# A graph layer and a routed feed-forward on one core: one VectorE and GpSimd split of the hidden tiles moved, expert loops written out

## The chip, the core and the metric

The kernel runs on one core of one Trainium2 chip. A core has five engines that run their own instruction streams and meet only through semaphores: TensorE (PE), VectorE (DVE), ScalarE (ACT), GpSimd (POOL) and SyncE (SP, which here only issues DMAs). The metric is the device time of one execution in microseconds. Three runs of the kernel before gave 443.09, 443.64 and 443.69 us; the median is 443.64 us.

## The reference

`x` has 16 batches of 512 tokens of 256 numbers (8192 tokens), `adj` is 512 x 512, and there are eight experts with hidden width 512.

```
def gnn(x, adj, W, b):                      # x is layernormed by the caller
    mi = x @ W[:, :256].T ; mj = x @ W[:, 256:].T
    deg = adj.sum(axis=1)
    return deg * (mi + b) + einsum('ij,bjo->bio', adj, mj)

def ffn(x, W1, b1, W2, b2, Wg, bg):         # x is layernormed by the caller
    idx = argmax(x @ Wg + bg)               # one expert per token
    for e in range(8):
        h = relu(x @ W1[e] + b1[e])
        out = where(idx == e, h @ W2[e] + b2[e], out)

x = x + gnn(layernorm(x), adj, ...)
x = x + ffn(layernorm(x), ...)
```

## The kernel before

**Arithmetic.** Every float32 factor is split into a high part, which TensorE can multiply in one pass, and a low part, the rest. A product is then high x high + high x low + low x high, so each low part has to be made by a subtraction on an engine before TensorE needs it.

**First phase.** Sixteen batches go through the graph layer (`proj_j`, `proj_i` at L474 to L492, `agg` at L503). Behind each batch DVE adds TensorE's sum to the rows (`add_x1`, L829), takes the statistics, and chooses each token's expert (`choose`, `count_chosen`, `shift2`, `find_slots`, L847 to L892); TensorE ranks the tokens of a batch by expert (`ranks`, L523). POOL adds `mi` to `x` (`add_mi`, L1205, two halves of a batch), computes the inverse deviations (`scale1`, `scale2`, L1189 and L1201), and scatters every row with an indirect DMA into the region of its expert in DRAM (`scatter_rows`, L1213, four DMAs a batch). `add_x1` for the last two tiles of a batch waits for the second half of `add_mi`. What POOL does at the end of the phase is written out by hand from L1236 on.

**Second phase.** Each expert's rows are read back in tiles of 256 tokens through a ring of eight (`load_tile`, L373, on SP). There are 36 such tiles here. The first three belong to expert 0 and are written out by hand, mixed into the end of the first phase; the other 33 are run by loops whose trip counts are known only on the chip. For a tile `g` TensorE does 24 products for the first layer, in four chunks of the hidden width (`first_layer`, L586), the four transposes of tile `g + 1` (`transpose_rows`, L577), and 24 products of the second layer, chunk by chunk (`second_layer`, L597).

The other engines, for the same tile:

- ACT evicts each hidden chunk through Relu to `hr`, and for chunks 0 and 1 once more as the high part `hh` (`hidden`, L758); then the high part of the transposed rows `zt_h`, the normalised rows `zn` of tile `g + 2`, and a quarter of the next expert's weights as high part (`split_quarter`, L688).
- DVE makes the low parts `hl_` of chunks 0, 1 and 2 (L971), the high parts of chunks 2 and 3 (L967), the low part `zt_l` (L958), a quarter of the next expert's weights as low part (L953, for the first four tiles of experts 1 to 6), copies the token numbers (`tok`, L990) and writes `y` out of PSUM (`finish_tile`, L987).
- POOL makes the low part `hl_` of chunk 3 (L1265), which TensorE waits for with `s_hl3`, then the residual and bias `res` (L1270), the token numbers `tok_early` (L1275), and scatters `y` in two indirect DMAs (`store_tile`, L1246). DVE cannot write `y` before `tok_early` is done, and POOL cannot start the scatters before `y`.

**Order.** No scheduler is at work: each engine runs the text of its block in order. The loops over experts run over four pairs of experts. At the head of a pair every engine loads a word from SBUF with `tiles_of` (L274), which holds the tile counts of both experts and the number of tiles before them; DVE packs the four words in `make_table` (L1025) with the help of the table `earlier` that POOL writes at the start. Two inner loops over tiles follow, one for the even expert with the weights in `ew_h0`, `ew_l0` and one for the odd expert with its weights in the buffers of `xt_hi`, `xt_lo`.

Of the kernel before, what the change touches and what calls it, by code (L numbers as in the profile page):

```python
# [24 lines left out]
def moe_gnn_kernel(nc, x, x_t, adj_t, gnn_w, gnn_b, gnn_b_cols, w1, b1_cols, w2, b2, wg_cols, bg, out):  # L25
# [25 lines left out]
    with ExitStack() as ctx:  # L51
# [70 lines left out]
        table_f = sb("table_f", [P, 2, E])  # L122
        earlier = sb("earlier", [P, E, E])
        tiles_earlier = sb("tiles_earlier", [P, E, E])
# [7 lines left out]
        assert T // TILE + E < FIELD  # L132
        pair_f = sb("pair_f", [P, E // 2])
        pair_words = sb("pair_words", [P, E // 2], I32)
# [61 lines left out]
        CONSTS = 9 + X1S  # L196
# [52 lines left out]
        s_base = sem("tiles_before_steps")  # L249
# [10 lines left out]
        s_hl, s_hl3 = sem("hidden_low"), sem("hidden_low_of_the_last_chunk")  # L260
# [61 lines left out]
        def _(sp):  # L322
# [74 lines left out]
            with sp.Fori(0, E // 2) as pair:  # L397
                counts = tiles_of(sp, pair)
                for i in range(2):
                    e = 2 * pair + i  # L400
                    tiles, base = counts[i]
                    sp.wait_ge(s_fill, 16 * (e + 2))
                    hold(sp)
                    for parity in range(2):
                        sp.wait_ge(s_sc[parity], 16 * NT * B // 2)
                    first_row = sp.value_load(table_i[0:1, 3, bass.ds(e, 1)], min_val=0, max_val=(E - 1) * CAP + EARLY * TILE)
                    with sp.Fori(0, tiles) as n:
                        load_tile(EARLY + base + n, sp.snap((first_row + n * TILE).with_bounds(min_val=0, max_val=E * CAP - TILE)))
# [4 lines left out]
            for n in range(2):  # L413
                load_tile(EARLY + total + n, 0)
# [894 lines left out]
```

## Time and profile before

| What | Value |
|---|---|
| median of three runs | 443.64 us |
| the profiled execution | 442.65 us |
| its span, first to last instruction | 440.8 us |
| mean granted TensorE clock | 0.99 of full speed |
| PE busy | 415.8 us (94%) |
| PE weight loads busy | 401.4 us (91%) |
| DVE busy | 321.4 us (73%) |
| POOL busy | 312.5 us (71%) |
| ACT busy | 250.9 us (57%) |
| DMA | 57.78 MB, mean 131 GB/s |

All durations come from the profiled execution. The span runs from the first instruction to the last; the time of that execution is 1.85 us longer. An engine counts as busy only while a compute instruction runs on it; register, branch and semaphore instructions do not count, nor do those that issue DMAs on SP and ACT. POOL's indirect DMAs do count, because POOL makes their descriptors. The chain of waits is followed backwards from the last instruction, so it names one possible path. The first phase ends near 175 us, the loops over the experts run from about 219 us to about 430 us.

### The profile page before, as it was taken

The numbers are of one execution on the slowest core, as the hardware profiler recorded it, in microseconds if no ns is written. First come the engines' busy times: TensorE is split into PE (matmuls) and PEld (weight loads), VectorE is DVE, ScalarE is ACT, GpSimd is POOL, SyncE is SP. The second block draws the span as 40 slices with busy tenths as digits, with TensorE's granted clock in tenths as the row PEclk, the third lists the DMA queues.
The fourth block names the chain that finished last, engine by engine and source line by source line (L and its number), as shares of the span: only waits on it lengthen the run. The fifth ranks groups of instructions, "written<-read, shape, count | busy, mean of one in ns | idle before, by whom it ended". The sixth has DMA issues, their size and how long they took to land.

```text
span 440.8 us, 12121 instructions
## 1 busy us (share of the span) xinstructions
PE 415.8 (94%) x3386; PEld 401.4 (91%) x3387; DVE 321.4 (73%) x839; ACT 250.9 (57%) x607; POOL 312.5 (71%) x351
## 2 busy tenths in 40 slices
PE   9899999999999999969899899999899998999990
PEld 6699999999999999959799899999899998999990
DVE  5759888888888888887766677667567686576550
ACT  5854444444455554444667567666666755765670
POOL 6265888888888888766367667677677767667762
PEclk9999999999999999998999999999999999999997
DMA  7972444444444441244435364252252522221110
GB/s 251 347 252 98 145 145 144 145 145 146 145 145 146 145 143 51 95 151 169 144 118 187 103 217 129 80 168 96 87 172 91 177 66 102 73 79 49 46 48 4
DMA packets 40479, 57.78 MB, mean 131 GB/s; under 512 B 4734, under 2 KB 29182, under 8 KB 40448
## 3 DMA queue, kind: packets, MB, share of 16 engines
q1 hardware_dynamic: 29536, 35.22, 25.3%
q0 software_dynamic: 6624, 16.92, 10.1%
q10 hardware_dynamic: 4288, 5.25, 3.6%
q8 instruction: 16, 0.26, 0.3%
q14 instruction: 15, 0.12, 0.1%
HBM read 38.07 MB, written 20.62 MB: 133 GB/s over the span
## 4 chain that ended last, share of the span: by engine, by line
PE 37%; POOL 26%; issue 15%; DMA 7%; DVE 6%; POOLq 5%; SPq 1%; ACT 0%; DVEq 0%; ACTq 0%
PE ao_ps L519 12%; PE pi_ps L498 10%; PE pj_ps L498 10%; POOL res L1270 9%; POOL out L1176 7%; DMA rt<-expert_rows 5%; POOL hl_ L1265 4%; POOL tok_early L1275 3%; DVE y L993 2%; PE ao_ps L515 2%; POOL expert_rows L1219 2%; POOLq L1262 1%; DMA out<-y,tok 1%; POOLq L1270 1%; PE zt_ps L426 1%
## 5 line engine op out<-in xcount | busy, mean ns | idle before, releaser
L1176 POOL DMA_INDIRECT out<-y,tok x72 | 75.3, 1046 | 65.0 <-DVE y L993 52.8
L1219 POOL DMA_INDIRECT expert_rows<-x,slot_i x64 | 68.8, 1074 | 21.0 <-issue 16.4
L761 ACT ACTIVATE hr<-pj_ps,b_t 128x256 f32<-128x256 f32 x72 | 34.2, 475 | 74.1 <-PE pj_ps L593 72.4
L675 ACT ACTIVATE mj_h<-pj_ps,rs 128x264 fp32r<-128x264 f32 x64 | 30.7, 481 | 65.6 <-PE pj_ps L498 64.0
L971 DVE TENSOR_TENSOR hl_<-hr,hh 128x256 fp32r<-128x256 f32 x108 | 46.0, 427 | 28.2 <-ACT hh L764 25.4
L519 PE MATMUL ao_ps<-mj_h,adj_h 128*128 128x264 f32 x256 | 64.8, 284 | 0.0
L519 PE MATMUL ao_ps<-mj_l,adj_h 128*128 128x264 f32 x256 | 64.8, 284 | 0.0
L1211 POOL TENSOR_TENSOR x<-xin,mi 128x528 f32<-128x528 f32 x32 | 44.7, 1397 | 12.0 <-ACT xin L686 11.9
L519 PEld LDWEIGHTS ao_ps<-mj_l,adj_h 128*128 128x128 f32 x256 | 48.2, 188 | 0.0
L519 PEld LDWEIGHTS ao_ps<-mj_h,adj_h 128*128 128x128 f32 x256 | 48.2, 188 | 0.0
L607 PE MATMUL ao_ps<-ew_h,hh 128*128 128x256 f32 x152 | 45.5, 299 | 1.9 <-POOL hl_ L1265 1.1
L751 ACT ACTIVATE zn<-rt 128x256 f32 (+1 forms) x76 | 41.3, 597 | 3.0 <-DMA rt<-expert_rows 3.0
L607 PE MATMUL ao_ps<-ew_l,hh 128*128 128x256 f32 x152 | 42.7, 281 | 0.0
L607 PE MATMUL ao_ps<-ew_h,hl_ 128*128 128x256 f32 x152 | 42.7, 281 | 0.0
L1270 POOL TENSOR_TENSOR res<-rt,b_sb 128x512 f32 x33 | 42.7, 1293 | 0.0
L607 PE MATMUL ao_ps<-xt_hi,hh 128*128 128x256 f32 x136 | 40.6, 298 | 0.8 <-POOL hl_ L1265 0.8
L684 ACT ACTIVATE mi<-pi_ps,ds 128x264 f32<-128x264 f32 x64 | 30.8, 481 | 16.2 <-PE pi_ps L498 16.2
L607 PE MATMUL ao_ps<-xt_lo,hh 128*128 128x256 f32 x136 | 38.1, 280 | 0.0
L607 PE MATMUL ao_ps<-xt_hi,hl_ 128*128 128x256 f32 x136 | 38.1, 280 | 0.0
L761 ACT ACTIVATE hr<-pi_ps,b_t 128x256 f32<-128x256 f32 x72 | 34.7, 483 | 5.2 <-PE pi_ps L593 3.7
L498 PE MATMUL pj_ps<-gw_h,xt_hi 128*128 128x264 f32 x128 | 37.1, 290 | 0.6 <-DVE mj_l L826 0.6
L498 PE MATMUL pi_ps<-gw_h,xt_hi 128*128 128x272 f32 x128 | 37.0, 289 | 0.4 <-ACT xin L686 0.4
(194 smaller groups left out, 1383.9 us busy)
## 6 DMA issues: line engine op xcount, KB each, us to landing
rt<-expert_rows SPq DMA_DIRECT2D x38, 260.0 KB
xt<-x_t SPq DMA_DIRECT2D x16, 512.0 KB, 4.7
xin<-x SPq DMA_DIRECT2D x16, 512.0 KB, 3.7
stage<-L_ffn_W ACTq DMA_DIRECT2D x10, 512.0 KB
stage<-L_ffn_W SPq DMA_DIRECT2D x6, 512.0 KB
expert_rows<-filling SPq DMA_DIRECT2D x9, 260.0 KB, 2.9
out<-y,tok POOLq DMA_INDIRECT x72
stage<-adj_t SPq DMA_DIRECT2D x2, 512.0 KB, 7.6
```

The lines of the kernel that those rows point to most:

```text
L498: m = pe.matmul(bank, xpart[b % 2][:, d, tokens], gw[:, first + d, 0:width], start=(k == 0), stop=(k == 3 * KD - 1))
L519: m = pe.matmul(bank, (adj_h, adj_l)[a][:, j, tokens], mj[b % 2][:, j, :], start=False, stop=(j == NT - 1 and a == parts[-1] and mj is mj_l))
L607: m = pe.matmul(y_ps[t], hid[:, c, t * P:(t + 1) * P], w[:, c, :], start=(c == 0 and hid is hh and k == 0), stop=(c == KH - 1 and hid is hl_))
L675: act.activation(mj_h[b % 2][:, t, :], pj_ps[t % 2][:, 0:GX], ACT.Identity, scale=rs1[b % 2][:, t:t + 1]).then_inc(s_mjh, 1)
L684: act.activation(mi[b % 2][:, t, :], pi_ps[t % 2][:, 0:GX], ACT.Identity, scale=ds1[b % 2][:, t:t + 1]).then_inc(s_mi, 1)
L751: act.activation(zn[:, t, :], row[:, 0:D], ACT.Identity, scale=row[:, D + 1:D + 2], bias=row[:, D + 2:D + 3]).then_inc(s_zn, 1)
L761: act.activation(hr[:, c, :], h_ps[c], ACT.Relu, bias=b1_t[:, bass.ds(e * KH + c, 1)]).then_inc(s_hr, 1)
L971: dve.tensor_tensor(hl_[:, c, :], hr[:, c, :], hh[:, c, :].bitcast(F32), ALU.subtract).then_inc(s_hl, 1)
L1176: pool.indirect_dma_start(out=out_rows, out_offset=bass.IndirectOffsetOnAxis(ap=tokens.bitcast(U32), axis=0), in_=values, in_offset=None, ...
L1211: pool.tensor_tensor(x1[b % X1S][:, ts, 0:GX], xin[b % XINS][:, ts, :], mi[b % 2][:, ts, :], ALU.add).then_inc(s_q, 1)
L1219: pool.indirect_dma_start(out=rows, out_offset=bass.IndirectOffsetOnAxis(ap=slot_i[b % 2][:, t:t + 1].bitcast(U32), axis=0), in_=x1[b % X1 ...
L1270: pool.tensor_tensor(res[:], rt[:, bass.ds(g % RING, 1), :, 0:D].rearrange("p a t d -> p (a t) d"), b2_sb[:, bass.ds(e * D, D)].unsqueeze( ...
```

## The change

Four things change.

- DVE makes the low part of all four hidden chunks in the loops, as it already did in the three tiles written out; POOL no longer has that instruction. POOL's `res` now waits until all four low parts are done.
- The loops over pairs of experts are gone. The eight experts are written out one behind the other, each with its own loop over tiles. The expert's number is a constant there, so the slices of biases and weights have constant addresses, and tests that only the first or last expert needed are decided when the program is built. The counts of four experts stand in one word. ACT, DVE, POOL and SP read a word ahead of expert 0 and of expert 4; TensorE reads both words ahead of the transposes of tile 3. The number of tiles before an expert is summed up by each engine in registers.
- DVE packs the words with two instructions fewer, and POOL no longer writes `earlier`.
- At the end of the first phase POOL does the second half of `add_mi` of the last batch (batch 15) before the four scatters of batch 13 and before `scale2` of batch 14, rather than behind them, and `scale2` of batch 14 comes after one of these scatters rather than after two.

```diff
-        def tiles_of(engine, pair):
-            word = engine.value_load(pair_words[0:1, bass.ds(pair, 1)], min_val=1, max_val=FIELD ** 3 - 1)
-            most = T // TILE
-            tiles = [engine.snap((word % FIELD).with_bounds(min_val=1, max_val=most)),
-                     engine.snap((word // FIELD % FIELD).with_bounds(min_val=1, max_val=most))]
-            before = engine.snap((word // FIELD ** 2).with_bounds(min_val=0, max_val=most + E - 2))
-            return [(tiles[0], before), (tiles[1], engine.snap((before + tiles[0]).with_bounds(min_val=1, max_val=most + E - 1)))]
+        def tiles_of(engine, n):
+            word = engine.value_load(words[0:1, n:n + 1], min_val=1, max_val=FIELD ** WORD - 1)
+            return [engine.snap((word // FIELD ** j % FIELD).with_bounds(min_val=1, max_val=T // TILE + 1)) for j in range(WORD)]
+        def behind(engine, base, tiles):
+            return engine.snap((base + tiles).with_bounds(min_val=1, max_val=EARLY + T // TILE + E))
...
             def second_layer(g, i, chunks=range(KH)):
                 pe.wait_ge(s_y, TH * (g + 1))
                 for c in chunks:
-                    if c < KH - 1:
-                        pe.wait_ge(s_hl, (KH - 1) * g + c + 1)
-                    else:
-                        pe.wait_ge(s_hl3, g + 1)
+                    pe.wait_ge(s_hl, KH * g + c + 1)
...
             def all_experts():
                 pe.wait_ge(s_table, TABLE)
+                counts = [tiles for n in range(E // WORD) for tiles in tiles_of(pe, n)]
                 transpose_rows(EARLY)
-                with pe.Fori(0, E // 2) as pair:
-                    counts = tiles_of(pe, pair)
-                    for i in range(2):
-                        e = 2 * pair + i
-                        tiles, base = counts[i]
-                        pe.wait_ge(s_ewl, QUARTERS * e + QUARTERS // 2)
-                        hold(pe)
-                        with pe.Fori(0, tiles) as n:
-                            ffn(EARLY + base + n, e, i)
+                base = EARLY
+                for e in range(E):
+                    pe.wait_ge(s_ewl, QUARTERS * e + QUARTERS // 2)
+                    with pe.Fori(0, counts[e]) as n:
+                        ffn(base + n, e, e % 2)
+                    base = behind(pe, base, counts[e])
...
             def hidden_parts(g, chunks):
                 for c in chunks:
                     dve.wait_ge(s_hr, KH * g + c + 1)
...
-                    if c < KH - 1:
-                        if c >= HALF_H:
-                            dve.wait_ge(s_hh, (KH - HALF_H) * g + c - HALF_H + 1)
-                        dve.tensor_tensor(hl_[:, c, :], hr[:, c, :], hh[:, c, :].bitcast(F32),
-                                          ALU.subtract).then_inc(s_hl, 1)
+                        dve.wait_ge(s_hh, (KH - HALF_H) * g + c - HALF_H + 1)
+                    dve.tensor_tensor(hl_[:, c, :], hr[:, c, :], hh[:, c, :].bitcast(F32),
+                                      ALU.subtract).then_inc(s_hl, 1)
...
-            scatter_rows(B - 3, range(HALF))
+            add_mi(B - 1, 1)
+            scatter_rows(B - 3, range(1))
             scale2(B - 2)
-            scatter_rows(B - 3, range(HALF, NT))
-            add_mi(B - 1, 1)
+            scatter_rows(B - 3, range(1, NT))
             scatter_rows(B - 2, range(1))
             scale2(B - 1)
             scatter_rows(B - 2, range(1, NT))
...
-                    with pool.Fori(0, tiles) as n:
-                        g = EARLY + base + n
-                        pool.wait_ge(s_hh, (KH - HALF_H) * (g + 1))
-                        pool.tensor_tensor(hl_[:, KH - 1, :], hr[:, KH - 1, :], hh[:, KH - 1, :].bitcast(F32),
-                                           ALU.subtract).then_inc(s_hl3, 1)
-                        pool.wait_ge(s_rt, 16 * (g + 2))
+                with pool.Fori(0, tiles) as n:
+                    g = base + n
+                    pool.wait_ge(s_hl, KH * (g + 1))
+                    pool.wait_ge(s_rt, 16 * (g + 2))
```

The order of POOL's instructions at the end of the first phase, before (`x1_3` in L1211 is the last batch, `x1_1` with `slot_i1` is batch 13, `x1_2` in L1203 is batch 14):

```order
L1211 TENSOR_TENSOR x1_3<-xin0,mi1 128x2x264
L1219 DMA expert_rows<-x1_1,slot_i1 69632x260 x2
L1203 TENSOR_TENSOR x1_2<-ve2,minus_half 128x4
L1219 DMA expert_rows<-x1_1,slot_i1 69632x260 x2
L1211 TENSOR_TENSOR x1_3<-xin0,mi1 128x2x264
```

And the same place now:

```order
L1196 TENSOR_TENSOR x1_3<-xin0,mi1 128x2x264 x2
L1204 DMA expert_rows<-x1_1,slot_i1 69632x260
L1188 TENSOR_TENSOR x1_2<-ve2,minus_half 128x4
L1204 DMA expert_rows<-x1_1,slot_i1 69632x260 x3
```

The second addition of batch 15 has moved up past four scatters and one small power; the power has moved behind the addition and ahead of one scatter.

DVE's instructions for one tile of the loop that splits weights, before, from the third hidden chunk on:

```order
L967 CAST hh<-hr 128x256
L971 TENSOR_TENSOR hl_<-hr,hh 128x256
L963 REGISTER_ALU
L967 CAST hh<-hr 128x256
L957 REGISTER_ALU
L958 TENSOR_TENSOR zt_l<-zt_ps,zt_h 128x512
```

And now:

```order
L964 CAST hh<-hr 128x256
L966 TENSOR_TENSOR hl_<-hr,hh 128x256
L960 REGISTER_ALU
L964 CAST hh<-hr 128x256
L966 TENSOR_TENSOR hl_<-hr,hh 128x256
L954 REGISTER_ALU
L955 TENSOR_TENSOR zt_l<-zt_ps,zt_h 128x512
```

One subtraction has come in between the last high part and `zt_l`; the rest of the tile stands as it did.

POOL's instructions for one tile of the loop, before:

```order
L1265 TENSOR_TENSOR hl_<-hr,hh 128x256
L1267 ISA
L1270 ISA x2
L1270 TENSOR_TENSOR res<-rt,b2_sb 128x512
L1275 ISA
L1275 COPY tok_early<-rt 128x2
L1248 REGISTER_ALU
L1176 DMA out<-y,tok 8192x256
L1248 REGISTER_ALU
L1176 DMA out<-y,tok 8192x256
```

And now:

```order
L1251 REGISTER_ALU
L1253 ISA
L1253 TENSOR_TENSOR res<-rt,b2_sb 128x512
L1258 ISA
L1258 COPY tok_early<-rt 128x2
L1233 REGISTER_ALU
L1161 DMA out<-y,tok 8192x256
L1233 REGISTER_ALU
L1161 DMA out<-y,tok 8192x256
```

The subtraction is gone from POOL and nothing has taken its place.

## Rows read from the trace of the kernel before

**Rows 1.** The page: shares of the chain of waits by engine.

```profile
PE 37%; POOL 26%; issue 15%; DMA 7%; DVE 6%; POOLq 5%; SPq 1%; ACT 0%; DVEq 0%; ACTq 0%
```

**Rows 2.** Waits, 219 to 440 us: engine line, waited for, us, times, longest.

```profile
PEld ao_ps L607 <- POOL hl_ L1265: 5.6, 17, 1.0
PEld pj_ps L593 <- issue: 4.3, 5, 1.3
DVE hl_ L971 <- ACT hh L764: 24.7, 49, 1.9
```

**Rows 3.** Timeline, PE, starts of transposes: start, us, engine line op out<-in.

```profile
220.53 0.38 PE L583 MATMUL zt_ps<-ident,zn 128*128 128x128 f32 x2
...
226.67 0.38 PE L583 MATMUL zt_ps<-ident,zn 128*128 128x128 f32 x2
...
232.80 0.27 PE L583 MATMUL zt_ps<-ident,zn 128*128 128x128 f32 x1
...
245.33 0.27 PE L583 MATMUL zt_ps<-ident,zn 128*128 128x128 f32 x1
...
252.97 0.27 PE L583 MATMUL zt_ps<-ident,zn 128*128 128x128 f32 x1
...
271.68 0.27 PE L583 MATMUL zt_ps<-ident,zn 128*128 128x128 f32 x1
...
278.11 0.27 PE L583 MATMUL zt_ps<-ident,zn 128*128 128x128 f32 x1
...
427.29 0.38 PE L583 MATMUL zt_ps<-ident,zn 128*128 128x128 f32 x2
```

**Rows 4.** Timeline, POOL, one tile of expert 2 (with weights split).

```profile
271.32 1.00 POOL L1176 DMA_INDIRECT out<-y,tok  x1 [1.41 <-DVE y L993]
272.62 1.12 POOL L1176 DMA_INDIRECT out<-y,tok  x1 [0.30 <-issue]
273.76 0.75 POOL L1265 TENSOR_TENSOR hl_<-hr,hh 128x256 fp32r<-128x256 f32 x1
274.45 1.28 POOL L1270 TENSOR_TENSOR res<-rt,b_sb 128x512 f32 x1
275.67 0.67 POOL L1275 COPY tok_early<-rt 128x2 int32 x1
```

**Rows 5.** Timeline, DVE, that tile and a later one.

```profile
274.75 1.54 DVE L953 TENSOR_TENSOR xt_lo<-stage,xt_hi  x1 [1.06 <-ACT xt_hi L693]
...
285.39 0.43 DVE L971 TENSOR_TENSOR hl_<-hr,hh 128x256 fp32r<-128x256 f32 x1
285.74 0.35 DVE L967 CAST hh<-hr 128x256 fp32r<-128x256 f32 x1
286.23 0.69 DVE L958 TENSOR_TENSOR zt_l<-zt_ps,zt_h 128x512 fp32r<-128x512 f32 x1
287.92 0.78 DVE L953 TENSOR_TENSOR ew_l<-stage,ew_h  x1 [1.00 <-ACT ew_h L693]
...
288.86 0.75 DVE L993 TENSOR_TENSOR y<-ao_ps,res 128x256 f32<-128x256 f32 x2
```

**Rows 6.** Timeline of three engines, end of the first phase.

```profile
183.80 0.17 ACT L686 ACTIVATE xin<-pi_ps 128x8 f32<-128x8 f32 x1
...
186.06 1.05 POOL L1203 TENSOR_TENSOR x<-ve,minus_half 128x4 f32<-128x4 f32 x1
...
189.62 1.32 POOL L1211 TENSOR_TENSOR x<-xin,mi 128x528 f32<-128x528 f32 x1
...
188.95 2.03 DVE L884 TENSOR_TENSOR seen<-seen,added 128x8 bf16<-128x8 bf16 x1
...
191.45 0.39 PE L515 MATMUL ao_ps<-gb_rows,deg_w 128*128 128x264 f32 x1 [1.67 <-DVE x L832]
```

**Rows 7.** Timeline of DVE and PE, ahead of the loops.

```profile
217.41 0.68 DVE L958 TENSOR_TENSOR zt_l<-zt_ps,zt_h 128x512 fp32r<-128x512 f32 x1
...
218.14 0.38 PE L593 MATMUL pj_ps<-zt_l,ew_h 128*128 128x256 f32 x1 [1.24 <-DVE zt_l L958]
```

**Rows 8.** DMA queues, 210 to 441 us: queue, kind, packets, MB, share.

```profile
q8 instruction: 3, 0.05, 0.1%
q14 instruction: 2, 0.02, 0.0%
```

More of the change, by code:

```diff
@@ L121, in moe_gnn_kernel @@
         big_i = sb("big_i", [1, 1], I32)
[L122 to L124 removed]
+        tiles_f = sb("tiles_f", [P, E])
         table_i = sb("table_i", [P, 4, E], I32)
@@ L396, in _ @@
             sp.wait_ge(s_table, TABLE)
[L397 to L411 removed]
+            base = EARLY
+            for e in range(E):
+                if e % WORD == 0:
+                    counts = tiles_of(sp, e // WORD)
+                tiles = counts[e % WORD]
+                sp.wait_ge(s_fill, 16 * (e + 2))
+                for parity in range(2):
+                    sp.wait_ge(s_sc[parity], 16 * NT * B // 2)
+                first_row = sp.value_load(table_i[0:1, 3, e:e + 1], min_val=0, max_val=(E - 1) * CAP + EARLY * TILE)
+                with sp.Fori(0, tiles) as n:
+                    load_tile(base + n, sp.snap((first_row + n * TILE).with_bounds(min_val=0, max_val=E * CAP - TILE)))
+                if e < E - 1:
+                    fill_behind(e + 1)
+                base = behind(sp, base, tiles)
             for n in range(2):
[L414 to L415 removed]
+                load_tile(base + n, 0)
+            sp.wait_ge(s_rt, 16 * (base + 3))
             hold(sp)
[L417 removed]
+            sp.wait_ge(s_out, 16 * TH * (base + 1))
             hold(sp)
@@ L1119, in _ @@
             dve.wait_ge(s_table, TABLE)
-            with dve.Fori(0, E // 2) as pair:
-                counts = tiles_of(dve, pair)
-                for i in range(2):
-                    e = 2 * pair + i
-                    tiles, base = counts[i]
-                    more = QUARTERS * ((e + 1) // E) if i else QUARTERS * ((E - e) // E)
-                    with dve.Fori(0, tiles) as n:
-                        g = EARLY + base + n
-                        hidden_parts(g, range(KH))
-                        low_transposed(g + 1)
-                        with dve.If(n + more < QUARTERS):
+            base = EARLY
+            for e in range(E):
+                if e % WORD == 0:
+                    counts = tiles_of(dve, e // WORD)
+                tiles = counts[e % WORD]
+                i = e % 2
+                splits = 1 <= e < E - 1
+                with dve.Fori(0, tiles) as n:
+                    g = base + n
+                    hidden_parts(g, range(KH))
+                    low_transposed(g + 1)
+                    if splits:
+                        with dve.If(n < QUARTERS):
                             split_quarter(e + 1, 1 - i, n)
-                        finish_tile(g)
-                    with dve.If(tiles + more < QUARTERS):
+                    finish_tile(g)
+                if splits:
+                    with dve.If(tiles < QUARTERS):
                         for k in range(1, QUARTERS):
@@ L1136, in _ @@
                                 split_quarter(e + 1, 1 - i, k)
+                base = behind(dve, base, tiles)
         @block.gpsimd
@@ new lines, in _ @@
+            base = EARLY
+            for e in range(E):
+                if e % WORD == 0:
+                    counts = tiles_of(pool, e // WORD)
+                tiles = counts[e % WORD]
+                with pool.Fori(0, tiles) as n:
+                    g = base + n
+                    pool.wait_ge(s_hl, KH * (g + 1))
+                    pool.wait_ge(s_rt, 16 * (g + 2))
+                    pool.wait_ge(s_y, TH * (g + 1))
+                    hold(pool)
+                    pool.tensor_tensor(res[:], rt[:, bass.ds(g % RING, 1), :, 0:D].rearrange("p a t d -> p (a t) d"),
+                                       b2_sb[:, e * D:(e + 1) * D].unsqueeze(1).to_broadcast([P, TH, D]),
+                                       ALU.add).then_inc(s_free, 1)
+                    pool.wait_ge(s_tok, g + 1)
+                    hold(pool)
+                    pool.tensor_copy(tok_early[:].unsqueeze(2), rt[:, bass.ds(g % RING, 1), :, D:D + 1].rearrange("p a t d -> p (a t) d").bitcast(I32)).then_inc(s_free, 1)
+                    pool.wait_ge(s_tok, g + 2)
+                    store_tile(g)
+                base = behind(pool, base, tiles)
```

108 lines of the change are left out of this document (39 added, 69 removed).

## Prediction, made before the changed kernel ran

> **What bounds the kernel now.** I read the page's chain of waits first. PE has 37% of it and POOL 26% [rows 1], though PE is busy 94% of the span and POOL 71%. So TensorE sets most of the time, and somewhere POOL stands in its way. The waits of the stretch from 219 to 440 us say where: weight loads of the second layer waited 17 times for POOL's `hl_`, 5.6 us in total, and first-layer loads waited 4.3 us, five times, for nothing that the profile shows [rows 2]. Then I took the start of PE's transposes as the mark of a tile. There are 33 marks, so 32 intervals, from 220.53 to 427.29 us: 206.76 us, or 6.46 us a tile [rows 3]. An early tile of expert 1 takes 232.80 - 226.67 = 6.13 us and shows no wait. A tile of expert 2 takes 278.11 - 271.68 = 6.43 us. A tile that holds the head of a pair takes 252.97 - 245.33 = 7.64 us. If all 32 ran at 6.13 us they would take 196.2 us, so 10.6 us is there to be had in the loops.
>
> Why 6.43: POOL's own round is exactly that long. From the first scatter at 271.32 to the end of `tok_early` at 276.34 it works with small gaps (1.00, 0.30, 1.12, 0.75, 1.28, 0.67 us), 5.02 us, and then it sits 1.41 us until DVE has written the first half of `y` and the next scatter is under way [rows 4]. 5.02 + 1.41 = 6.43. POOL's round closes on itself, and PE follows it.
>
> **POOL without the subtraction.** `hl_` starts at 273.76 and `res` at 274.45 [rows 4], so 0.69 us leaves the round: 6.43 - 0.69 = 5.74 us, below PE's 6.13. What is late next is TensorE itself. POOL then waits for data, 0.39 us a tile, and the lag that had built up over an expert's tiles does not build up.
>
> **DVE with the fourth subtraction.** It adds one instruction of 0.43 us a tile, 33 times 0.43 = 14.2 us of busy time [rows 5]. Where it goes decides the matter. The last high part ends at 286.09, so the new low part runs to about 286.55, `zt_l` starts at 286.55 rather than 286.23 and ends near 287.25. The next thing is the weight quarter at 287.92, which had waited 1.00 us for ACT. So 0.3 us of delay falls into 1.00 us of idle time, and nothing behind it moves. TensorE gets chunk 3 earlier than before: POOL took 0.75 us and began when it was free, DVE takes 0.43 us right away. `res`, which now waits for it, can start at about 286.55, where POOL's `hl_` would have held it until about 286.8. In front of the first chunk of the next tile DVE has slack in tiles without lag, since it still waits for ACT's `hh` there (24.7 us over 49 waits in the loops [rows 2]). I cost this edit at nothing. Without that cover it is 0.43 x 33 = 14.2 us, which would be slower than now.
>
> One row speaks against this cover: a weight quarter takes 0.78 us at 287.92 but 1.54 us at 274.75, where it runs beside `res` until 275.73 [rows 4, 5]. It looks blocked until `res` ends, with its own 0.75 us behind. With `res` from 286.55 to 287.85 it is over when the quarter starts, so I take 0.78; the other end is 0.76 us more in each of the 24 tiles that split weights.
>
> The Trainium skill says the same in "SBUF — State Buffer", section "Who interferes with whom": a VectorE instruction with two inputs in SBUF contends with a GpSimd instruction that reads SBUF, and the second one to issue waits for all of the first. The new subtraction has two SBUF inputs. By that rule its free place in the tile is only free as long as POOL is in a scatter or waiting, which is how the low part at 285.39 stands, unstretched at 0.43 us; by that rule nothing is added to the sum either, but the case in which the two meet has a chance of its own below.
>
> **The loops written out.** A pair's head cost TensorE 7.64 - 6.13 = 1.5 us, of which about 0.3 is POOL's lag; 1.2 us is the read of the word. Three heads stand inside the interval (before experts 2, 4 and 6), 3.6 us, and TensorE reads no word there now. The four entries into odd experts share what is left of the unexplained waits, 4.3 - 3.6 = 0.7 us, some 0.15 us each. I give all seven entries this price, 1.0 us together. It cannot be below nothing, and at the upper end an entry costs as much as a pair's head, 1.2 us, or 8.4 us for seven. I choose the low end because an odd expert's entry is the same thing as the new ones: the end of one loop and the start of another, with no word read. Expert 4's word on ACT, DVE, POOL and SP falls behind a tile without weights to split, where these engines have more slack than the 1.2 us. The loops then take 196.2 + 1.0 = 197.2 us: 9.6 us gained.
>
> **The words read ahead of tile 3.** TensorE now reads two words before the transposes of tile 3. One costs 1.2 us by the pair's head, so two cost 1.2 to 2.4 us, between the end of tile 2 and the transposes. Behind them TensorE waited 1.24 us at 218.14 for `zt_l`, which DVE finished at 218.09 and which was late because of weight quarters, not because of the transposes [rows 7]. That covers most: the cost lies between 0 and 1.2 us, and I take 0.4. DVE's shorter table, two instructions of about 0.2 us, I count at nothing: TensorE has work at that point.
>
> **POOL's order at the end of the first phase.** The second half of the last addition needs ACT's `xin`, ready at 183.97. It used to run from 189.62 to 190.94 [rows 6]; now it can run from about 184.05 to 185.4, in a time when POOL was waiting for slots. One scatter follows (about 1.0 us with a gap of 0.2), so `scale2` starts at about 186.7 rather than 186.06: 0.65 us late, and with it DVE's choice of experts. But the last step of that choice, `seen`, took from 188.95 to 190.98, 2.03 us for 8 columns, and ended just when the addition did; `add_x1` stood behind it, and TensorE waited 1.67 us for that until 191.45. With the addition gone from there I take 0.2 us, as for DVE's other steps of this size: `seen` runs from 189.6 to 189.8, and TensorE goes on at about 190.3, 1.1 us earlier. If something else held `seen` up, the edit costs 0.65 us instead. The scatters of batch 13 end about 2 us later, but the tile that needs them is read into the ring well ahead of its use. The gain passes on, because TensorE, DVE and POOL all hang on `add_x1` and the last choice there.
>
> **The sum**, against the profiled execution's own 442.65 us: - 9.6 (loops) - 1.1 (end of first phase) + 0.4 (words) = - 10.3, so 432.35 us. That execution was 0.99 us below the median of the runs, 443.64. I carry this over: 433.3 us.
>
> **The rivals.**
>
> *Entries of loops are dear.* Every expert now has code that has not run yet. If each of the seven entries costs TensorE 1.2 us, or another engine so much that TensorE feels it, 8.4 us replace 1.0 and the time is 433.3 + 7.4 = 440.7 us. For it: the 4.3 us of waits that nothing explains. Against it: the first phase is straight code never run before, and TensorE shows no such waits there.
>
> *The lag stays on DVE.* POOL's `res` and DVE meet after all, in the 24 tiles with weights. DVE's own work would be 4 x 0.43 + 2 x 0.32 + 0.69 + 1.54 + 0.17 + 0.75 = 5.5 us, with its waits for ACT (24.7 / 33 = 0.75) 6.25 us, and with POOL waiting in turn for the last low part the round could come back to 6.43 us. 24 x 0.30 = 7.2 us stay: 440.5 us. For it: the quarter of 1.54 us. Against it: POOL's round is self-correcting below 6.13 us.
>
> *Slower: code is fetched again in every round of a loop.* The place is the jump back of a long loop. TensorE's code for one expert is now written eight times, ACT's and DVE's too, and some loops must lie across a border of whatever piece of code is held. In the loops of the kernel before only 3 and 2 packets of instructions were moved after 210 us [rows 8]: two bodies stay on the core. If a jump back has to wait 1.2 us, as at a pair's head, nine such jumps eat the gain; with half of the 33 rounds it is 17 x 1.2 = 20.4 us, 453.7 us. The packets will tell: tens of them in the loops, rather than some more than five.
>
> The Trainium skill, "Runtime: NRT & Kernel Launch", section "Instruction fetch mechanics", has the rule behind this: fetching is sequential in blocks of 16 KiB with two held, a taken branch to a place outside them must wait for a fetch, and unrolled code is preferred. A loop body shorter than a block always lies within two, so by that rule the jumps back are free and only entries are at risk; it speaks for the sum, and against this rival. The packets of [rows 8] agree for the old loops; no row shows the new ones.
>
> *TensorE's pace is not 6.13 us but is set by something that the lag hides*, so that the change gives only the heads and the first-phase part: 443.64 - 3.6 - 1.1 + 1.4 = 440.3 us.
>
> **How the numbers follow.** The forecast has 0.62, dear entries 0.17, the lag on DVE 0.10, the refetched loops 0.05, the hidden pace 0.06. The forecast's own range is 431 to 436. The three cases near 440.5 each shade into it (an entry at half price gives 437), so most of what lies between them is taken in with an upper end of 438.5; the lower end of 430.5 allows the loops a pace of 6.05 us. A difference of 0.2% (0.9 us) is about what a measurement of this kernel can tell from none. Faster by more than that: 0.92. Within it: 0.03. Slower by more: 0.05.
>
> **What would show it.** In the changed kernel's timeline: transposes 6.1 us apart in all tiles of an expert, the last as the first; no wait of the second layer for `hl_`; `res` starting right behind DVE's fourth low part, with POOL idle between its second scatter and `res`; weight quarters of 0.8 us and none of 1.5; steps between experts within 0.3 us of 6.13; `seen` at 0.2 us and TensorE back at about 190.3 us. Wrong would be: transposes 6.4 us apart (lag), DVE's `y` followed at once by `hl_` of the next tile, waits of 1 us for "issue" at entries, or tens of instruction packets in the loops.

## The result and the profile after

The changed kernel takes 429.57 us (median of four runs, 428.65 to 430.62), the kernel before beside it 443.37 us (442.50 to 443.69). The ratio is 0.9683, with a 95% interval from 0.9662 to 0.9704: 13.8 us less. The forecast was 433.3 us with a range from 430.5 to 438.5. The direction and the mechanism were right; the time is 3.7 us below the forecast and 0.9 us below the range, and the gain is 13.8 us where 10.3 us were forecast.

The profiled execution took 428.65 us, its span is 426.9 us (before 440.8). From the page, engines and chain:

```profile
PE 410.0 (96%) x3386; PEld 400.4 (94%) x3386; DVE 323.4 (76%) x869; ACT 253.5 (59%) x606; POOL 289.8 (68%) x315
...
PE 55%; POOL 23%; issue 14%; DVE 4%; DMA 1%; POOLq 1%; ACT 1%; DVEq 0%; ACTq 0%
...
L966 DVE TENSOR_TENSOR hl_<-hr,hh 128x256 fp32r<-128x256 f32 x144 | 61.0, 426 | 23.8 <-ACT hh L757 19.5
...
L1253 POOL TENSOR_TENSOR res<-rt,b_sb 128x512 f32<-128x512 f32 x33 | 42.8, 1296 | 17.5 <-DVE hl_ L966 10.7
```

PE's share of the chain rose from 37% [rows 1] to 55%. DVE now makes all 144 low parts, 36 tiles by four; POOL waits for them 10.7 us in all. The waits from 217.9 to 427 us (engine line, waited for, us, times, longest), all that name PE or its weight loads as the one that waits, and the largest of POOL and DVE:

```profile
POOL out L1161 <- DVE y L983: 47.7, 33, 2.3
DVE hl_ L966 <- ACT hh L757: 17.5, 50, 1.0
...
POOL res L1253 <- DVE hl_ L966: 10.7, 8, 3.6
...
PEld pj_ps L592 <- issue: 0.2, 1, 0.2
```

The 5.6 us of waits for `hl_` and the 4.3 us for nothing shown [rows 2] are gone; 0.2 us is left. The transposes, as in [rows 3]:

```profile
224.12 0.38 PE L582 MATMUL zt_ps<-ident,zn 128*128 128x128 f32 x2
...
230.25 0.49 PE L582 MATMUL zt_ps<-ident,zn 128*128 128x128 f32 x3
...
254.69 0.27 PE L582 MATMUL zt_ps<-ident,zn 128*128 128x128 f32 x1
...
260.69 0.27 PE L582 MATMUL zt_ps<-ident,zn 128*128 128x128 f32 x1
...
272.71 0.27 PE L582 MATMUL zt_ps<-ident,zn 128*128 128x128 f32 x1
...
278.85 0.38 PE L582 MATMUL zt_ps<-ident,zn 128*128 128x128 f32 x2
...
413.08 0.38 PE L582 MATMUL zt_ps<-ident,zn 128*128 128x128 f32 x2
```

A tile of expert 1 takes 6.13 us as before. Expert 2 takes 6.09 us (248.60 to 254.69) for its first tile and 6.00 us for later ones (254.69 to 260.69). The step from expert 2 to expert 3 takes 6.14 us (272.71 to 278.85), so its entry costs nothing that shows. The first transposes of the loops start at 217.99 and the last at 413.08: 195.09 us, where it was 206.76, and TensorE is busy in all of them.

One tile of expert 2 on POOL and on DVE, the same kind of tile as [rows 4, 5]:

```profile
272.05 0.99 POOL L1161 DMA_INDIRECT out<-y,tok  x1 [1.41 <-DVE y L983]
273.35 1.12 POOL L1161 DMA_INDIRECT out<-y,tok  x1 [0.30 <-issue]
274.75 1.29 POOL L1253 TENSOR_TENSOR res<-rt,b_sb 128x512 f32<-128x512 f32 x1 [0.28 <-issue]
276.00 0.18 POOL L1258 COPY tok_early<-rt 128x2 int32 x1
```

```profile
273.20 0.42 DVE L966 TENSOR_TENSOR hl_<-hr,hh 128x256 fp32r<-128x256 f32 x1
273.54 0.28 DVE L964 CAST hh<-hr 128x256 fp32r<-128x256 f32 x1
273.86 0.42 DVE L966 TENSOR_TENSOR hl_<-hr,hh 128x256 fp32r<-128x256 f32 x1
274.20 0.68 DVE L955 TENSOR_TENSOR zt_l<-zt_ps,zt_h 128x512 fp32r<-128x512 f32 x1
```

The fourth low part ends at 274.28 at its unstretched 0.42 us, and `res` starts 0.47 us behind it. POOL no longer sets the pace: no instruction of TensorE waits for it or for `hl_` in the loops.

The time of the span divides as follows. Up to the end of ACT's `xin` of the last batch (183.97 before, 183.79 now) -0.18 us; from there to the first transposes of the loops 36.56 to 34.20, -2.36; the loops -11.67; from the last transposes to the end 13.51 to 13.82, +0.31. Together -13.9 us, the difference of the spans. Times "from `xin`" below count from that end, because it varies by 1.5 us over the profiled executions (183.8 to 185.3).

### The profile page after: what moved, and what is told of

Same layout as the page of the kernel before. It is cut to its first block, busy times and chain, and to the rows that moved or that the text cites. A ratio compares the mean times of both kernels' runs of the same rounds, so it can differ in the third digit from the quotient of the medians.

```text
span 426.9 us, 11721 instructions
## 1 busy us (share of the span) xinstructions
PE 410.0 (96%) x3386; PEld 400.4 (94%) x3386; DVE 323.4 (76%) x869; ACT 253.5 (59%) x606; POOL 289.8 (68%) x315
## 4 chain that ended last, share of the span: by engine, by line
PE 55%; POOL 23%; issue 14%; DVE 4%; DMA 1%; POOLq 1%; ACT 1%; DVEq 0%; ACTq 0%
PE ao_ps L603 22%; PE pj_ps L592 11%; PE pi_ps L592 11%; POOL expert_rows L1204 10%; POOL x L1196 8%; PE zt_ps L582 3%; POOL rs L1179 3%; PE pi_ps L497 2%; PE pj_ps L497 2%; PE ao_ps L518 2%; DMA out<-y,tok 1%; PE zt_ps L425 1%; POOL x L1188 1%; POOL out L1161 1%; POOL ds L1184 1%
## 5 line engine op out<-in xcount | busy, mean ns | idle before, releaser
L966 DVE TENSOR_TENSOR hl_<-hr,hh 128x256 fp32r<-128x256 f32 x144 | 61.0, 426 | 23.8 <-ACT hh L757 19.5
L1253 POOL TENSOR_TENSOR res<-rt,b_sb 128x512 f32<-128x512 f32 x33 | 42.8, 1296 | 17.5 <-DVE hl_ L966 10.7
L603 PE MATMUL ao_ps<-ew_h,hh 128*128 128x256 f32 x152 | 44.1, 290 | 0.5 <-DVE hl_ L966 0.4
L603 PE MATMUL ao_ps<-xt_hi,hh 128*128 128x256 f32 x136 | 39.5, 290 | 0.0
```

The costliest lines, as they stand in the source:

```text
L603: m = pe.matmul(y_ps[t], hid[:, c, t * P:(t + 1) * P], w[:, c, :], start=(c == 0 and hid is hh and k == 0), stop=(c == KH - 1 and hid is hl_))
L966: dve.tensor_tensor(hl_[:, c, :], hr[:, c, :], hh[:, c, :].bitcast(F32), ALU.subtract).then_inc(s_hl, 1)
L1253: pool.tensor_tensor(res[:], rt[:, bass.ds(g % RING, 1), :, 0:D].rearrange("p a t d -> p (a t) d"), b2_sb[:, e * D:(e + 1) * D].unsqueeze( ...
```

## The experiments

Each ratio is against the kernel before, run beside that experiment (its medians lie between 443.33 and 443.99 us). Medians of runs that did not stand beside each other are therefore compared to within some 0.7 us only; where less is at stake, the readings go by the traces.

**The order of POOL's instructions alone**, put into the kernel before:

```diff
-scatter_rows(B - 3, range(HALF)); scale2(B - 2); scatter_rows(B - 3, range(HALF, NT)); add_mi(B - 1, 1)
+add_mi(B - 1, 1); scatter_rows(B - 3, range(1)); scale2(B - 2); scatter_rows(B - 3, range(1, NT))
```

> The kernel before with only POOL's new order at the end of the first phase. Theory (chain and clock): TensorE goes on with the last aggregation some 1.4 us earlier, because DVE's `seen` no longer stands 2 us beside POOL's addition, and the 3.4 us at half clock, which fell on saturated work at 200 to 204 us, fall on a time when TensorE is going to wait anyway. The first transposes of the loops start 2.0 to 2.8 us earlier and the time is 2.3 us lower (441.1 of 443.4). Rival (chain alone, as predicted): 1.1 us lower, with the half clock still on saturated work. Second rival: it gains nothing here since the table with two instructions more, or the loops' lag, take it up.

Measured: 442.24 us against 443.33, ratio 0.9963 (0.9936 to 0.9989). `seen` on DVE, timeline:

```profile
190.62 0.17 DVE L884 TENSOR_TENSOR seen<-seen,added 128x8 bf16<-128x8 bf16 x1
190.71 0.16 DVE L889 SCALAR_TENSOR_TENSOR x<-st,x 128x4 f32<-128x4 f32 x1
190.78 0.43 DVE L832 TENSOR_TENSOR x<-ao_ps,x 128x264 f32<-128x264 f32 x1
```

0.17 us instead of 2.03 [rows 6]. `add_x1` starts 5.63 us from `xin`, where it was 7.01. The gain is 1.1 us, the rival's and not the theory's 2.3: the half-clock stretch stayed on saturated work, near 200 to 204 us.

**The low part alone**, put into the kernel before, with its loops over pairs kept:

```diff
-pool.tensor_tensor(hl_[:, KH - 1, :], hr[:, KH - 1, :], hh[:, KH - 1, :].bitcast(F32), ALU.subtract)
+pool.wait_ge(s_hl, KH * (g + 1))        # DVE: hl_ of all four chunks
```

> The kernel before with only the last chunk's low part moved to DVE, loops over pairs of experts kept. Theory (POOL's round sets the pace): tiles come 6.0 to 6.13 us apart, the three heads of pairs keep their 1.2 us, so the time falls by 10.6 - 3.6 = 7.0 us, plus 1 us because even experts run at 6.0: about 8 us (435.5). Rival (the gain comes from the loops being written out, since fewer register instructions let TensorE and POOL run faster): at most 3 us.

Measured: 433.87 us, ratio 0.9778 (0.9736 to 0.9820), 9.5 us less, 1.6 us below what was expected. The loops take 196.68 us. The heads of the pairs are still there, but the waits of TensorE at them are another size. Waits, 221.8 to 420 us:

```profile
PEld pj_ps L593 <- issue: 1.5, 3, 0.7
PE pj_ps L593 <- issue: 1.0, 3, 0.5
```

Three waits of 0.5 us and not of 1.3 [rows 2]: a tile with a head takes 6.73, 6.51 and 6.64 us and not 7.64. The forecast had given the heads to the written-out loops. More than half of their price went with POOL's subtraction.

**The changed kernel with the low part back on POOL:**

> The changed kernel with the last chunk's low part back on POOL. Theory (POOL's round sets the pace): the round is 6.43 us again and, as no head of a pair gives POOL time to catch up, the lag lasts from expert 1 to expert 6; 24 tiles with weights lose 0.3 to 0.4 us each, about 8 to 9 us: 438 us. Rival (gain from the written loops): within 3 us of the changed kernel, 431 to 432.5 us.

Measured: 439.26 us, ratio 0.9917 (0.9890 to 0.9945), 9.7 us over the changed kernel. The loops take 205.06 us, most tiles of experts 2 to 6 take 6.2 to 6.6 us, and POOL has its old instructions:

```profile
274.54 0.99 POOL L1174 DMA_INDIRECT out<-y,tok  x1 [1.40 <-DVE y L993]
...
276.98 0.75 POOL L1263 TENSOR_TENSOR hl_<-hr,hh 128x256 fp32r<-128x256 f32 x1
277.67 1.29 POOL L1268 TENSOR_TENSOR res<-rt,b_sb 128x512 f32<-128x512 f32 x1
```

**The changed kernel with POOL's old order:**

> The changed kernel with POOL's old order at the end of the first phase. Theory (chain and clock): 2.0 to 2.5 us slower, 431.6 to 432.1 us, with `seen` at 2.0 us again and the half-clock stretch back near 200 us. Rival (chain alone): 1.1 us slower. If the written loops or the shorter table also helped ahead of the loops, the difference is smaller than what this order brings in the kernel before.

Measured: 431.11 us, ratio 0.9717 (0.9675 to 0.9759), 1.5 us over the changed kernel, between the theory's 2.0 to 2.5 and the rival's 1.1. The half-clock stretch did not go back to 200 us; it lies at about 193 to 196 us. The long `seen` is back, and again it ends with POOL's addition (190.89 + 1.31 = 192.20, 190.22 + 2.01 = 192.23):

```profile
190.22 2.01 DVE L881 TENSOR_TENSOR seen<-seen,added 128x8 bf16<-128x8 bf16 x1
...
190.89 1.31 POOL L1196 TENSOR_TENSOR x<-xin,mi 128x528 f32<-128x528 f32 x1
```

**Low part and order together, loops over pairs kept:**

> The kernel before with two parts of the change: DVE makes all four low parts, and POOL's addition of the last batch stands ahead of the scatters of batch 13. The loops over pairs and the word at the head of a pair stay as before. If the parts add up, this is the kernel with the low part alone (433.87 us) less what the order gave alone (1.1 us) or next to the other parts (1.5 us): 432.4 to 432.8 us; the loops from the first to the last transposes take 196.7 us as with the low part alone, and the written-out loops with the two words are then worth 2.8 to 3.2 us. Rival: the 2.8 us of the written-out loops contain a part that the order gives only beside them, by where the half-clock stretch falls. Then this kernel comes out under 431.5 us or over 433.5 us, with one half-clock stretch more or less than the two that the kernel with the low part alone had.

Measured: 432.28 us, ratio 0.9717 (0.9673 to 0.9761). That is 1.6 us under the low part alone, as far as the two medians can be compared, so the two parts add up. The written-out loops with the two words are worth the rest, 432.28 - 429.57 = 2.7 us. Of this the loops show 1.46 us (196.55 to 195.09). The profiled executions differ by a further 1.98 us ahead of the loops (36.18 us from `xin`, 34.20 in the changed kernel), where this kernel has a stretch at half clock on saturated work (216.6 to 220 us; more on that below), and the changed kernel has none there. Its trace has one stretch, that of the low part alone had two, so that share goes with where the clock fell; whether the way the loops are written had a part in that, no run separates.

**Twelve extra matmuls in TensorE's idle at the end of the first phase**, of constants, into PSUM that nobody reads, in the kernel before. TensorE's idle there is before a stretch at half clock at 200 us, and the question was whether work in it moves that stretch:

```diff
+if t == NT - 1 and s == B: pe.wait_ge(s_xg, NT * B); busy(5)    # then busy(7) behind the tile
```

> The kernel before with twelve matmuls on constants (128x512, bf16, into a PSUM bank that nobody reads) put where TensorE idles at the end of the first phase: five ahead of the ranks of batch 14 and seven ahead of the last aggregation. Theory (half-clock stretch): the granted clock stays at full level from 190 to 206 us, so the first chunk of the second tile starts 0.9 us or more earlier after the last `xin` than in the kernel before (18.76 us there), and the time is 0.5 to 1 us lower, although work was added. Rival (the half clock is not bound to that idle time, or its cost is hidden): same time as before or up to 1 us more, for the added matmuls.

Measured: 443.77 us, ratio 1.0000 (0.9988 to 1.0011). The stretch stayed: 200.8 to 204.2 us, at the same work. The theory that the idle of TensorE at 190 us places it fell, as far as this run fills that idle: 0.5 us of it were left, ahead of 190.53.

**`scale2` of batch 14 ahead of all scatters of batch 13**, in the changed kernel, to save the 0.5 us by which it still starts late, counted from `xin`:

```diff
-scatter_rows(B - 3, range(1)); scale2(B - 2); scatter_rows(B - 3, range(1, NT))
+scale2(B - 2); scatter_rows(B - 3)
```

> The changed kernel with POOL's `scale2` of batch 14 straight behind the last addition, ahead of all four scatters of batch 13. Theory (the choice of batch 14 waits for `scale2`, which waits for the one scatter ahead of it): `scale2` starts at 185.8 rather than 186.4 counted as in the changed kernel, `add_x1` of the last batch comes 0.6 us earlier and the time is 0.3 to 0.6 us lower (429.1). Rival (TensorE is bound from there on by the scatters or by row loads): no change.

Measured: 430.47 us, ratio 0.9700 (0.9684 to 0.9717), no gain. `add_x1` did come earlier (the next transposes 5.09 us from `xin`, 5.64 in the changed kernel), but in the profiled execution the half-clock stretch lay at 199.6 to 203 us, on saturated work, and the loops began 34.82 us from `xin` rather than 34.20. What the edit is worth without that was not measured.

**A subtraction of the same size left on POOL, which nobody waits for**, in the changed kernel:

```diff
+pool.wait_ge(s_hh, (KH - HALF_H) * (g + 1))
+pool.tensor_tensor(spare[:], b2_sb[:, 0:D], b2_sb[:, D:2 * D], ALU.subtract)
 pool.wait_ge(s_hl, KH * (g + 1))
```

> The changed kernel with a subtraction of the same size (128x256 from two constant slices into a spare tile, read by nobody) at the place where POOL had the last chunk's low part. Theory (POOL's round of 6.4 us sets the pace): the round is 6.4 us again, lag builds up over an expert's tiles, DVE's `y` comes late and pushes the next tile's first low parts; 6 to 9 us slower, 436 to 438 us. Rival (TensorE's wait for its low part from POOL was all there was): nobody waits for this instruction, so less than 1 us slower.

Measured: 446.73 us, ratio 1.0079 (1.0062 to 1.0097), 17.2 us over the changed kernel: the sign of the theory, and about twice the 6 to 9 us that it gave. POOL in one tile, then DVE beside it:

```profile
271.43 1.07 POOL L1162 DMA_INDIRECT out<-y,tok  x1 [1.41 <-DVE y L984]
...
273.94 1.26 POOL L1251 TENSOR_TENSOR spare<-b_sb 128x256 f32<-128x256 f32 x1
275.17 1.28 POOL L1256 TENSOR_TENSOR res<-rt,b_sb 128x512 f32<-128x512 f32 x1
276.40 0.18 POOL L1261 COPY tok_early<-rt 128x2 int32 x1
277.98 1.06 POOL L1162 DMA_INDIRECT out<-y,tok  x1 [1.41 <-DVE y L984]
```

```profile
273.60 1.00 DVE L951 TENSOR_TENSOR xt_lo<-stage,xt_hi  x1
```

The round is 277.98 - 271.43 = 6.55 us. The spare subtraction takes 1.26 us and not 0.75, because DVE's weight quarter runs until 274.60: 0.66 us of waiting and 0.60 of work. With that POOL's round is longer than TensorE's tile, a lag builds up, DVE waits 45.4 us for `tok_early` (10.8 in the changed kernel) and TensorE 13.2 us for `hl_`. So the block also works from DVE onto POOL. The longer round alone does not give 17.2 us: about 5 us of it lie in five single steps of 7.1 to 8.4 us, in the second or third tile of an expert, and no run says why.

**The weights of the odd experts in other buffers** (`adj_h`, `adj_l`, free by then, in place of `xt_hi`, `xt_lo`), in the changed kernel:

```diff
-ew_h = [sb("ew_h0", [P, W1N + W2N], F32R)[:], xt_hi[:].rearrange("p i n -> p (i n)")]    # ew_l likewise
+ew_h = [sb("ew_h0", [P, W1N + W2N], F32R)[:], adj_h[:].rearrange("p i n -> p (i n)")]
```

> The changed kernel with the split weights of odd experts in the tiles of the adjacency matrix instead of those of the transposed x; for that ACT splits expert 1's weights behind the transposes of tile 2 instead of ahead of tile 0. It asks why tiles of odd experts take 6.13 us and later tiles of even experts 6.00 us. Theory A (where the weights lie in SBUF): odd tiles change their pace, to 6.00 us or to another value. Theory B (where the code lies or what it holds): odd tiles stay at 6.13 us. The time may move by some tenths for the splits that come later.

Measured: 429.03 us, ratio 0.9688 (0.9660 to 0.9715), no difference in time. Of the two theories A holds: the tiles of expert 1 are 6.00 and 6.01 us apart:

```profile
225.45 0.60 PE L582 MATMUL zt_ps<-ident,zn 128*128 128x128 f32 x4
...
231.45 0.60 PE L582 MATMUL zt_ps<-ident,zn 128*128 128x128 f32 x4
...
237.46 0.60 PE L582 MATMUL zt_ps<-ident,zn 128*128 128x128 f32 x4
```

The loops take 194.32 us, 0.77 less than in the changed kernel; two steps of 6.60 and 6.70 us, where TensorE waits 0.57 and 0.58 us for `hl_`, keep it from being more. Ahead of the loops 0.83 us were lost (35.03 us from `xin`, 34.20 in the changed kernel), with a half-clock stretch on saturated work (198.9 to 202.3 us); this run also splits expert 1's weights later there.

**DVE does the last low part twice**, in the changed kernel, the second time into a spare tile:

```diff
+if not isinstance(g, int):
+    dve.tensor_tensor(spare[:], hr[:, KH - 1, :], hh[:, KH - 1, :].bitcast(F32), ALU.subtract)
```

> The changed kernel, and in the loops DVE does the last low part's subtraction a second time, into a spare tile that nobody reads: 33 more instructions of 0.43 us, 14.2 us of DVE's time. Theory (DVE has the room in a tile, for the fourth subtraction and for one more): zt_l and the weight quarter come 0.45 us later, the quarter's wait for ACT (0.99 us at 251.65) shrinks to 0.5, and TensorE keeps 6.13 us in odd and 6.00 to 6.09 us in even experts: 429.6 us, at most 1 us more. Rival (DVE's place was just large enough): the quarters then run beside POOL's res and are stretched to 1.5 us, y comes later, POOL's round with it, and the time grows by 0.3 us in each of the 24 tiles with weights, 437 us; if all of it showed, 429.6 + 14.2 = 443.8 us.

Measured: 429.52 us, ratio 0.9677 (0.9632 to 0.9722). The 14.2 us of extra work cost nothing; DVE is busy 154.41 of 202 us in the loops. It had room for the fourth subtraction and has room for a fifth.

**POOL's addition beside the first steps of the choice of experts**, in the kernel before:

```diff
 scatter_rows(B - 3, range(HALF)); scale2(B - 2)
-scatter_rows(B - 3, range(HALF, NT)); add_mi(B - 1, 1)
+add_mi(B - 1, 1); scatter_rows(B - 3, range(HALF, NT))
```

> The kernel before with POOL's addition of the last batch right behind scale2 of batch 14, ahead of the last two scatters of batch 13 rather than behind them. Theory (a DVE instruction that reads two operands in SBUF can't run while POOL does such an addition, whichever step of the choice of experts it is): the addition runs from about 3.3 to 4.65 us after the end of ACT's xin of the last batch, beside the first steps of the choice, so one of the 0.19 us steps at L854 to L861 ends only with the addition (about 1.3 us long), all later steps are 0.19 to 0.21, and seen at L884 takes 0.17 us. The end of the choice is then as late as with seen blocked, within 0.5 us, and the time stays within 1 us of the kernel before. Rival (something of seen's own makes it long, its types or its wait): seen takes 2 us here as well and the early steps 0.19.

Measured: 443.32 us in one run, beside 443.99. POOL, then DVE:

```profile
186.91 1.04 POOL L1203 TENSOR_TENSOR x<-ve,minus_half 128x4 f32<-128x4 f32 x1
187.94 1.30 POOL L1211 TENSOR_TENSOR x<-xin,mi 128x528 f32<-128x528 f32 x1
```

```profile
187.99 1.30 DVE L854 TENSOR_TENSOR logit<-x 128x32 f32<-128x32 f32 x1 [0.77 <-POOL x L1203]
...
190.90 0.17 DVE L884 TENSOR_TENSOR seen<-seen,added 128x8 bf16<-128x8 bf16 x1
```

The block has moved from `seen` to `logit` at L854: 1.30 us instead of 0.19 (its length in the kernel before), from 187.99 to 189.29, and the addition runs from 187.94 to 189.24. It is not something of `seen`'s own.

## Why the prediction was wrong in size and right in kind

- **POOL without the subtraction: right, with one thing not seen.** POOL's round set the pace of 6.43 us. Taking the subtraction away, alone, gives 10.1 us in the loops; putting it back costs 9.7 us; a dummy in its place costs more than all of it. But 0.49 us of that round was a block by DVE: `tok_early` took 0.67 us and ended just behind DVE's weight quarter (276.34 and 276.29 in [rows 4, 5]). In the next tile of the kernel before, which splits no weights, it takes 0.18 us and the round, scatter to scatter, 5.94 us:

```profile
277.75 0.99 POOL L1176 DMA_INDIRECT out<-y,tok  x1 [1.41 <-DVE y L993]
...
282.10 0.18 POOL L1275 COPY tok_early<-rt 128x2 int32 x1
283.69 0.99 POOL L1176 DMA_INDIRECT out<-y,tok  x1 [1.40 <-DVE y L993]
```

  In both kernels `tok_early` takes 0.65 to 0.68 us in the 24 tiles that split weights and 0.17 to 0.20 us in the other nine. By these rows the subtraction made the round too long only together with this block; no run takes the block away by itself.
- **DVE with the fourth subtraction at nothing: right.** A fifth costs nothing either. The forecast's sign that no weight quarter takes 1.5 us did not come: of the 24 in the loops 22 take 0.72 to 1.24 us, and two take 1.66 and 1.56 us (from 348.93 and 355.06), still beside `res`. TensorE's steps there are 6.14 and 6.13 us, so it costs nothing. In the row of 274.75 [rows 5] only 0.56 us of the quarter lie behind the end of `res`, not 0.75.
- **Loops written out, the heads at 3 x 1.2 = 3.6 us: the share was wrong.** A head is 1.1 to 1.3 us when POOL's lag is there, 0.5 us when it is not. The written-out loops gained 1.5 us in the loops, while the subtraction gained 10.1 us rather than the 7.0 us that 9.6 - 3.6 + 1.0 left for it. What the sum lacked is in the next two points, not in this split. Why a head costs less without the lag, no run shows.
- **Entries at 7 x 0.15 = 1.0 us: wrong, first failed term.** The step from one expert to the next takes 6.08 to 6.14 us. Instruction packets after 210 us are 6 and 6, where 3 and 2 stood [rows 8], some more than five as forecast. With that and steps of 6.00 to 6.22 us within an expert the rival of refetched code is excluded.
- **6.13 us for all 32 tiles: wrong, second failed term.** 32 x 6.13 = 196.2 us against 195.09 measured, -1.1 us. The forecast took TensorE's pace from tiles of expert 1. [rows 3] holds no tile of an even expert without lag, but the same trace does, behind the heads of expert 4 (317.60 to 323.61, 6.01 us) and expert 6 (377.21 to 383.21, 6.00 us); the forecast called 6.13 TensorE's own without asking whether it holds for the other weight buffers. The two terms together are the 2.07 us that the loops gained beyond the forecast.
- **End of the first phase at -1.1 us: the mechanism right, the size wrong, third failed term.** `seen` is 0.17 us, TensorE goes on at 189.91 and the step to `add_x1` is 1.37 us shorter, not 1.1, because the choice starts only 0.50 us later from `xin` (3.67, before 3.17) and not 0.65; 1.86 us of `seen` less 0.50 is the step. The three pairs with and without the order are 1.1, 1.5 and 1.6 us apart; from `xin` to the transposes of tile 1 it is 16.62 us before and 15.07 now, 1.55 less. The first phase does not end near 175 us, as the text ahead of the forecast has it: in the kernel before the last batch's `seen` ends at 198.13.
- **What was not foreseen: 0.85 us of clock, fourth.** The profiled executions of both kernels have one stretch of about 3.4 us in which the granted clock is half (1.2 rather than 2.4 GHz). It begins at a different place. Windows of the kernel before, then of the changed one (columns: us, busy time of PE, PEld, DVE, ACT, POOL, granted clock, DMA share, GB/s):

```profile
196.00:200.10 4.10, 2.86 (x26) 2.45 (x25) 3.58 (x18) 1.66 (x4) 3.10 (x4) 1.00 0.98 326
200.10:203.60 3.50, 3.50 (x20) 3.50 (x19) 1.52 (x6) 1.57 (x3) 2.78 (x3) 0.52 0.62 220
203.60:206.00 2.40, 2.40 (x22) 2.40 (x22) 2.14 (x13) 1.93 (x5) 1.79 (x3) 0.99 0.31 111
```

```profile
186.00:190.60 4.60, 3.18 (x30) 2.82 (x29) 3.05 (x14) 1.59 (x3) 3.78 (x5) 1.00 0.46 132
190.60:194.10 3.50, 3.50 (x19) 3.50 (x18) 3.08 (x13) 0.94 (x3) 2.17 (x3) 0.51 0.24 90
194.10:206.00 11.90, 11.42 (x95) 10.74 (x95) 9.69 (x39) 7.20 (x16) 9.26 (x10) 1.00 0.72 232
```

  Before, it falls on the second layer of a tile: from the transposes of tile 1 to those of tile 2 take 5.33 us (200.59 to 205.92), and 4.48 us in the changed kernel (198.86 to 203.34), 0.85 us less. Now it falls ahead of a wait that TensorE has anyway: the changed kernel with the low part back on POOL shows no half-clock stretch at all and reaches the loops 34.12 us from `xin`, against 34.20. Where it falls is not settled by the change alone: with the same order and loops it began at 198.9 us in the profiled execution with the other buffers. So this 0.85 us is luck as far as the runs show. Its price goes by what it meets: the first layer of tile 3 took 6.04 us at half clock in the kernel with low part and order, 3.95 us in the changed one, of which 0.48 us is a longer wait for `zt_l` (1.30 against 0.82 us) and the other 1.6 us the clock. That it makes the 2 us of spread between runs of one kernel is likely, but was not measured.
- **Words ahead of tile 3 at +0.4 us: about nothing.** From the transposes of tile 2 to those of the loop it is 14.61 us before and 14.65 us now.

```profile
212.71 0.65 PE L582 MATMUL zt_ps<-ident,zn 128*128 128x128 f32 x4 [0.48 <-issue]
214.04 0.50 PE L592 MATMUL pj_ps<-zt_h,ew_h 128*128 128x256 f32 x2 [0.69 <-ACT zt_h L749]
...
215.58 0.50 PE L592 MATMUL pj_ps<-zt_l,ew_h 128*128 128x256 f32 x2 [0.82 <-DVE zt_l L955]
```

  The two words show as 0.48 us, and the wait for `zt_l` shrank from 1.24 [rows 7] to 0.82. The cover held, and nothing is left of the 0.4 us.

What stands between forecast and measurement in the span, 3.6 us (-13.9 measured, -10.3 in the sum), is then: entries 1.0, even experts' pace 1.1, end of the first phase 0.45 (1.55 against 1.1), clock 0.85, words 0.35, the earlier `xin` 0.2, less 0.3 us for the longer end. The range's lower end had allowed for a faster pace (6.05 us), but not for the others on top of it: all of them but the longer end point the same way.

The Trainium skill ("SBUF — State Buffer", section "Who interferes with whom") has the rule that explains `seen` and its kin: a DVE instruction with two SBUF inputs and a POOL instruction that reads SBUF exclude each other. The runs here agree in both directions, with 2.01 and 2.03 us for `seen` beside the addition, 0.17 us without, 1.30 us for `logit`, and on POOL 1.26 us for the spare subtraction and 0.67 us for `tok_early` behind DVE's quarter.

## To carry to other kernels

When an engine that is 71% busy has a round of its own that is longer than the tile of the busiest engine, the round has to be shortened (by its own work, or by what another engine's block adds to it), and a place for the work is wherever an engine already waits for somebody else in every tile; doubling the moved instruction tells in one run how much room is there. A pace that is to be applied to all tiles has to be read for every set of buffers, and waits that stand next to a lag can't be priced by themselves: measure them with the lag gone. A short instruction on DVE that takes many times its usual time and ends with one of POOL's points to a reordering that may cost nothing; here it was worth 1.1 to 1.6 us.

## What the runs showed of the hardware that was not expected

- **The pace of TensorE's products differs with the buffers that hold the weights.** Of 6.13 and 6.00 us, the second layer is 2.90 and 2.91, the transposes 0.35, and the 24 products of the first layer 2.88 us with the weights in `xt_hi` and `xt_lo`, 2.74 us with those in `ew_h0`, `ew_l0` and in `adj_h`, `adj_l`, where the first tile or two of an expert often take 2.83 us. The instructions are the same in both. Why it is these buffers, and why 2.83 us at first, stayed open.
- **The block between DVE and POOL lasts until the other's instruction ends**: `seen`, 0.17 us of work, took 2.01 us, of which 0.67 us lie ahead of the start of POOL's addition in the trace; `logit` in the other run only waited for its length. By these rows `seen` was even the first to start. That early part is not explained.
- **It is there in every tile that splits weights**: `tok_early`, 0.18 us of work, takes 0.65 to 0.68 us in all 24 of them, in both kernels.
- **The stretches at half clock were each about 3.4 us long**: twelve of the thirteen profiled executions had one (one of them two), beginning between 190 and 193, 198 and 201, or 216 and 219 us. Twelve more matmuls in TensorE's idle did not move the one of the kernel before.
